# Paired attention scores, rounds of an image pair, and another end of a four-block image kernel

### What is the reference?

```
L0: q = relu(x wq + bq) (8 channels), k = relu(x wk + bk) (8), v = x wv + bv (64)
    x = softmax(q k^T) v + x                       over the 256 tokens of an image
L1: h = group_norm(x, 32 groups) * scale + bias;  q, k, v = h W + b (64 channels each)
    x = x + (softmax(q k^T / 8) v) Wo + bo
L2: 8 heads of 8 channels, each token attends to itself and 6 hexagonal neighbours
    x = layer_norm(x + attention); x = layer_norm(x + relu(x w1^T + b1) w2^T + b2)
L3: 1x1 conv (64 to 128), batch norm, relu; grouped 3x3 conv (32 groups of 4), batch norm, relu;
    1x1 conv (128 to 64); out = relu(conv + x)
```

### What was edited?

- **Scores by pairs.** `kz0` and `kz1` are gone, with their zero fill on POOL. `k0` and `k1` hold the keys of several images together. `scores(p)` does both images of a pair: the products take only the image's own 32 rows (L0) or 64 rows (L1) of the PE array, alternating between the two images, into two of now four score banks. One copy moves the keys: DVE alone for L0, ACT with one activation instead of two for L1.
- **One transpose bank** instead of two (`T_BANK`); transposes(n) waits for the copy of image n - 1.
- **Rounds.** The loops run over rounds u = 1 to 7 of an image pair, each with a fixed order on every engine (diff). The start is written out ahead of them. The L0 values of the second group are projected in round 1.
- **POOL** gets the batch norm constants, w1g, centre_g and b3f, behind its four border turns; the batch norm vectors move from p0 to p2.
- **PE** runs head_sums(2) after the value projections of pairs 2 and 3.
- **End.** conv3(0) stands before conv2's last tap and finish(0) before conv2_out(1). For the second group PE adds the residual itself (`residual3`: a diagonal matrix scale2 times xhat, into the same bank ahead of conv3), and the bias and relu of its two halves are one op on ACT (n = 1) and one on DVE (n = 2). POOL makes only the first x2.

```diff
-        S_BANK = bank[0:3]
-        T_BANK = bank[3:5]
+        S_BANK = bank[0:4]
+        T_BANK = bank[4]
...
+            g.tensor_scalar(bnr[:, :], bn["v"], EPS_BN, None, ALU.add).then_inc(pool_step, 1)
...
+            g.tensor_scalar(w1g[:, :], table["w1T"], col("L2_conv_g1"), None, ALU.mult)
+            g.tensor_scalar(centre_g[:, :], centre, col("L2_conv_g1"), None, ALU.mult)
...
+            queries0(0)
+            exps(0)
+            exps(1)
+            exps(2)
+            queries0(1)
+            exps(3)
+            for u in range(ROUNDS):
+                copy_probT(2 * u)
+                if 0 < u < ROUNDS - 1:
+                    exps(2 * u + 2)
+                if 2 <= u < STEADY:
+                    keys_queries1(u - 2)
+                if u >= STEADY:
+                    keys_queries2(u - STEADY)
+                copy_probT(2 * u + 1)
+                if 0 < u < ROUNDS - 1:
+                    exps(2 * u + 3)
+                if 2 <= u < STEADY:
+                    values1(u - 2)
+                if u >= STEADY:
+                    values2(u - STEADY)
...
+            b, columns = RESULTS[1]
+            act.wait_ge(c3_ps, 2)
+            s.activation(fin[:, columns], b, ACT.Relu, bias=b3f[:, :]).then_inc(fin_act, 1)
+            keys0(0)
+            maxes(0)
+            maxes(1)
+            maxes(2)
+            normalise(0)
+            keys0(1)
+            maxes(3)
+            normalise(1)
+            normalise(2)
+            values0(0)
+            for u in range(1, ROUNDS):
+                if u < ROUNDS - 1:
+                    maxes(2 * u + 2)
+                else:
+                    key_products(0, (0,))
+                normalise(2 * u + 1)
+                residual(u - 1)
+                if u <= PAIRS:
+                    stats(u - 1)
+                if u == 1:
+                    values0(1)
+                if u < ROUNDS - 1:
+                    maxes(2 * u + 3)
+                if u <= PAIRS:
+                    group_variance(u - 1)
+                if u < ROUNDS - 1:
+                    normalise(2 * u + 2)
+                if u == 1:
+                    prepared()
+                if u <= PAIRS:
+                    group_norm(u - 1)
+            key_products(0, (1, 2))
+            key_products(1, (0,))
+            residual(ROUNDS - 1)
+            key_products(1, (1, 2))
...
+                else:
+                    v.tensor_scalar(fin[:, columns], b, b3f[:, :], 0.0, ALU.add, ALU.max).then_inc(fin_dve, 1)
                 for b in range(BLK):
-                    ins = mm(S_BANK[n % 3][:, b * TOK:(b + 1) * TOK], q[:, b * 128:b * 128 + 128], k,
-                             start=True, stop=True)
-                ins.then_inc(scores_ps, 1)
+                    for i in range(2):
+                        own = slice(first + height * i, first + height * i + height)
+                        ins = mm(S_BANK[2 * (p % 2) + i][:, b * TOK:(b + 1) * TOK], q[own, b * 128:b * 128 + 128],
+                                 k[own, :], start=True, stop=True)
+                        if b == BLK - 1:
+                            ins.then_inc(scores_ps, 1)
...
+            project0(0)
+            scores(0)
+            scores(1)
+            project0(1)
+            project0_values(0)
+            transposes(0)
+            scores(2)
+            transposes(1)
+            scores(3)
+            for u in range(1, ROUNDS):
+                transposes(2 * u)
+                attend(u - 1)
+                if u == 1:
+                    project0_values(1)
+                if 2 <= u < STEADY:
+                    project1(u - 2)
+                if u >= STEADY:
+                    project2(u - STEADY, 0)
+                    project2(u - STEADY, 1)
+                transposes(2 * u + 1)
+                if u <= PAIRS:
+                    group_stats(u - 1)
+                if u == 1:
+                    prepare()
+                if 2 <= u < STEADY:
+                    project1_values(u - 2)
+                if u >= STEADY:
+                    project2(u - STEADY, 2)
+                if 2 <= u < STEADY:
+                    scores(u + 2)
+            attend(ROUNDS - 1)
...
+                mm(b, scale2[:, :], xhat[:, 3, columns.start - 512:columns.stop - 512], start=True, stop=False)
...
+                if tap == TAPS - 1:
+                    conv3(0)
                 conv2(1, tap)
-            conv3(0)
+            residual3(1)
+            residual3(2)
             conv3(1)
             conv3(2)
```

More of the change, by code:

```diff
@@ L262, in build @@
         NATT = 2 * IMAGES
-        QK2_SLOTS, V2_SLOTS = (13, 15), (14, 16)
-        L0_BANKS = (bank[6], bank[7], bank[5])
+        ROUNDS = NATT // 2
+        STEADY = 2 + PAIRS
+        L0_BANKS = (bank[6], bank[7])
+        V0_BANKS = (bank[5], bank[7])
         PREP_BANK = bank[5]
@@ L382, in _ @@
             pool.wait_ge(affine_w, 1)
-            for gr in range(GROUPS):
-                pool.wait_ge(xhat_sb, 3 + gr)
-                g.tensor_scalar(x2[:, gr, :], xhat[:, 2 + gr, :], col("L2_conv_g2"), b3f[:, :], ALU.mult, ALU.add)\
-                    .then_inc(x2_ready, 1)
+            g.tensor_scalar(scale2[:, :], ident, col("L2_conv_g2"), None, ALU.mult).then_inc(scale2_ready, 1)
+            pool.wait_ge(xhat_sb, 3)
+            g.tensor_scalar(x2[:, :], xhat[:, 2, :], col("L2_conv_g2"), b3f[:, :], ALU.mult, ALU.add)\
+                .then_inc(x2_ready, 1)
         @block.scalar
@@ L401, in queries0 @@
                 s.activation(q0[:, gr, :], qb[:, 0:TOK], ACT.Relu, bias=col("L0_conv_bq")).then_inc(q0_sb, 1)
-            def keys0(gr):
-                kb = L0_BANKS[1]
-                for n in range(2):
-                    h = slice(32 * n, 32 * n + 32)
-                    s.activation(kz0[h, 4 * gr + n, :], kb[h, 0:TOK], ACT.Relu,
-                                 bias=col("L0_conv_bk")[h]).then_inc(kz0_act, 1)
-            queries0(0)
-            keys0(0)
             def exps(n):
@@ L434, in keys_queries1 @@
                 act.wait_ge(qkv1_ps, 3 * j + 2)
-                for i in range(2):
-                    h = slice(64 * i, 64 * i + 64)
-                    s.activation(kz1[h, 2 * j + i, :], W_BANK[1][h, 0:TOK], ACT.Identity,
-                                 bias=col("L1_conv_bk")[h]).then_inc(k1_sb, 1)
+                s.activation(k1[:, j, :], W_BANK[1][:, 0:TOK], ACT.Identity, bias=col("L1_conv_bk"))\
+                    .then_inc(k1_sb, 1)
             def values1(j):
@@ L785, in finish @@
                 dve.wait_ge(c3_ps, n + 1)
-                dve.wait_ge(x2_ready, 1 + (n > 0))
-                done(v.tensor_tensor(x3[:, columns], b, x2.rearrange("p g n -> p (g n)")[:, columns], ALU.add))
-                v.tensor_scalar(fin[:, columns], x3[:, columns], 0.0, None, ALU.max).then_inc(fin_sb, 1)
+                if n == 0:
+                    dve.wait_ge(x2_ready, 1)
+                    done(v.tensor_tensor(x3[:, columns], b, x2[:, :], ALU.add))
+                    v.tensor_scalar(fin[:, columns], x3[:, columns], 0.0, None, ALU.max).then_inc(fin_dve, 1)
+                else:
+                    v.tensor_scalar(fin[:, columns], b, b3f[:, :], 0.0, ALU.add, ALU.max).then_inc(fin_dve, 1)
             conv_weights()
@@ L799, in _ @@
             conv2_out(0)
+            finish(0)
             conv2_out(1)
-            for n in range(len(RESULTS)):
-                finish(n)
+            finish(2)
         @block.tensor
@@ L1142, in conv2, with residual3 @@
                     ins.then_inc(c2_ps, 1)
+            def residual3(n):
+                b, columns = RESULTS[n]
+                pe.wait_ge((c1_act, c1_dve)[n - 1], 2)
+                pe.wait_ge(scale2_ready, 1)
+                mm(b, scale2[:, :], xhat[:, 3, columns.start - 512:columns.stop - 512], start=True, stop=False)
             def conv3(n):
@@ L1154, in conv3 @@
                     pe.wait_ge(done_sem, n + 2)
-                    ins = mm(b[64 * k:64 * k + 64, :], c3[:, 2 * gr + k, :], c2out[:, gr, k, own], start=True, stop=True)
+                    ins = mm(b[64 * k:64 * k + 64, :], c3[:, 2 * gr + k, :], c2out[:, gr, k, own],
+                             start=n == 0, stop=True)
                 ins.then_inc(c3_ps, 1)
```

229 lines of the change are left out of this document (64 added, 165 removed).

### What does the profiler show before the change?

The page is one execution under the profiler, slowest core; times in us unless marked ns, Lnnn a source line. Parts: engine busy times, 40 slices in busy tenths (PEclk is TensorE's granted clock), DMA queues, the critical chain, the costliest instruction groups (busy, mean ns, idle before and its releaser), DMA issues.

```text
span 115.6 us, 2179 instructions
## 1 busy us (share of the span) xinstructions
PE 105.2 (91%) x804; PEld 64.1 (55%) x804; DVE 73.6 (64%) x190; ACT 55.9 (48%) x145; POOL 32.7 (28%) x38
## 2 busy tenths in 40 slices
PE   4989999899999998979988899999999999899960
PEld 1466957485968686746426379466632222367520
DVE  2057999987888868997895998882252513400382
ACT  2246975679697978684512102005283826200220
POOL 8993000808080830000000086893000020200000
PEclk9999999999999999999999999999999999999999
DMA  3990000000000000000000000000000000000005
GB/s 92 297 364 17 0 0 0 0 6 6 0 0 0 0 0 6 0 0 0 0 6 0 0 3 0 0 6 0 0 0 0 0 0 0 6 0 6 0 0 181
DMA packets 1593, 2.88 MB, mean 25 GB/s; under 512 B 176, under 2 KB 1200, under 8 KB 1584
## 3 DMA queue, kind: packets, MB, share of 16 engines
q1 hardware_dynamic: 1152, 2.08, 5.3%
q10 hardware_dynamic: 432, 0.67, 1.7%
HBM read 2.23 MB, written 0.52 MB: 24 GB/s over the span
## 4 chain that ended last, share of the span: by engine, by line
PE 65%; DVE 12%; ACT 11%; issue 6%; DMA 3%; ACTq 0%; DVEq 0%
PE bank L890 6%; PE quad L860 5%; PE bank L1061 5%; PE quad L1131 5%; PE quad L1036 4%; PE duo L1087 4%; ACT prob L418 4%; PE quad L1100 3%; PE bank L1111 3%; PE duo L981 3%; DMA p<-in_p 3%; PE duo L962 2%; PE duo L1131 2%; ACT probT L425 2%; DVE nmax L592 2%
## 5 line engine op out<-in xcount | busy, mean ns | idle before, releaser
L418 ACT ACTIVATE prob<-quad,nmax 128x256 f32<-128x256 f32 x32 | 14.9, 470 | 6.6 <-DVE nmax L592 6.1
L860 PE MATMUL quad<-kz,q 128*128 128x256 f32 x64 | 16.4, 383 | 0.3 <-ACT kz L407 0.3
L592 DVE TENSOR_REDUCE nmax<-quad 128x2 f32<-128x512 f32 x16 | 11.0, 690 | 5.1 <-PE quad L860 4.9
L860 PEld LDWEIGHTS quad<-kz,q 128*128 128x128 f32 x64 | 11.5, 190 | 2.1 <-issue 0.5
L374 POOL TENSOR_TENSOR avsum<-qkprod 128x384 f32<-128x384 f32 x4 | 4.0, 1000 | 26.0 <-DVE qkprod L729 26.0
L601 DVE TENSOR_SCALAR probn<-prob,rrec 128x256 f32<-128x256 f32 x32 | 9.9, 351 | 0.6
L1131 PE MATMUL quad<-pads,ctaps 32*32 32x512 f32 x144 | 9.2, 595 | 0.0
L1131 PE MATMUL bank<-pads,ctaps 32*32 32x512 f32 x72 | 9.2, 596 | 0.0
L1131 PE MATMUL duo<-pads,ctaps 32*32 32x512 f32 x72 | 8.8, 593 | 0.0
L357 POOL TENSOR_TENSOR grs<-gvar,minus_half 128x1 f32<-128x1 f32 x4 | 2.7, 682 | 20.6 <-DVE gvar L623 20.6
L890 PE MATMUL bank<-probT,v 128*64 128x256 f32 x56 | 7.6, 392 | 1.0 <-ACT probT L425 1.0
(11 more groups left out here) (171 smaller groups left out, 233.5 us busy)
## 6 DMA issues: line engine op xcount, KB each, us to landing
p<-in_p SPq DMA_DIRECT2D x1, 1010.0 KB, 7.2
xT<-in_xT SPq DMA_DIRECT2D x4, 128.0 KB, 4.1
p<-in_p ACTq DMA_DIRECT2D x1, 448.0 KB, 5.2
out_dram<-xT SPq DMA_DIRECT2D x1, 256.0 KB, 2.1
out_dram<-xT SPq DMA_DIRECT2D x2, 128.0 KB, 1.7
pv<-in_pv ACTq DMA_DIRECT2D x1, 128.0 KB, 3.4
p<-in_p ACTq DMA_DIRECT2D x1, 77.0 KB, 3.0
```

Of the source, the lines that this page charges most:

```text
L418: s.activation(prob[:, n % 3, b, :], S_BANK[n % 3][:, b * TOK:(b + 1) * TOK], ACT.Exp, bias=nmax[:, n, b:b + 1], accum_out=rsum[:, n, b:b ...
L592: v.tensor_reduce(nmax[:, n, :], S_BANK[n % 3].rearrange("p (b m) -> p b m", b=BLK), AX.X, ALU.max, negate=True).then_inc(max_ready, 1)
L860: ins = mm(S_BANK[n % 3][:, b * TOK:(b + 1) * TOK], q[:, b * 128:b * 128 + 128], k, start=True, stop=True)
```

### How long did it take before?

| what | us |
|---|---|
| median of 3 runs | 118.19 (117.38 to 118.2) |
| the profiled execution | 117.42 |
| its span | 115.6 |
| PE busy in it | 105.2 (91%) |
| DVE busy | 73.6 (64%) |
| ACT busy | 55.9 (48%) |
| POOL busy | 32.7 (28%) |

### What happened to the run time?

Faster: a run takes 2.8% less time than it did.

The changed kernel takes 114.68 us (median of 4 runs, 113.29 to 114.84) against 117.78 us of the kernel before in the same comparison (4 runs, 117.17 to 118.2): ratio 0.972, 95% interval 0.966 to 0.978. That is 3.1 us less; the forecast was 1.6 us less than the profiled execution of before and 2.0 less than its median. The profiled execution took 114.55 us, span 112.6, against 117.42 and 115.6. The profiled executions also differ in three things that are not steady from one execution to the next (arrival of the inputs, rate of PE at the start, a fall of its clock), so stages are compared inside an execution, from one event to the next.

A forecast was written before the change was run, and what follows sets the result against it. It took DVE, held by POOL's border op, to bound the new rounds, with PE's saving hidden. Terms -0.45 + 1.3 - 1.8 - 0.75 + 0.1 gave -1.6: 115.8 from the profiled 117.42, median put at 116.2, range 111.3 to 118.3.

The forecast's parts named there:

- The round: Rounds of image pairs in attention: DVE's order with POOL's hold makes 6.35 us against 5.91, +1.3 over three rounds.
- hT ends about 0.15 after the border op, however early it is called: DVE's hT waits for POOL's border op in each round, making the round 6.35 us; 5.15 if hT ran at once.
- Rival 1: The border op does not hold hT: rounds of 5.15, four times 1.2 less, total 111.4 us; chance 0.17.
- PE's saving "worth nothing in rounds 2 to 4": Paired scores cut PE's round by 0.66 to 5.0 us, hidden under DVE's 6.35, so no gain there.
- perfect pair: Lower bound for two images' scores side by side on PE: 0.86 us, against 1.72 for two calls; 1.06 taken.
- The start: Up to the first group variance: from 19.50 to 19.05 us, -0.45.
- The end of attention: From the fourth hT to the first projection of image pair 2: 12.2 us instead of 14.0, -1.8.
- Hex: Value projection of pair 2 before the third head sums: first hex exp 0.9 earlier, 0.15 taken back, -0.75 us.
- The tail: End of the kernel: conv3(0) costs before the last tap what it saves behind it, +0.1 us.
- Rival 2: Score tiles do not overlap, 1.72 a pair and a drain: +1.6, total 117.8 us; chance 0.10.
- Rival 3: POOL's border op catches a normalisation on DVE: rounds of 7.4, +4.4 in four rounds, total 120.6 us; chance 0.10.
- Rival 4: The change does little: half of the -1.8 at attention's end is missing, total 117.2 us; chance 0.15.

The follow-up runs named there:

- e12: The kernel before without its four POOL border ops, k2 and v2 zeroed by memset at the start instead: 118.3 us, ratio 1.007.
- e1: The changed kernel without POOL's four border ops, k2 and v2 zeroed at the start instead: 112.84 us, ratio 0.963.
- e2: The changed kernel with every score product over all 128 PE rows, so a pair's products cannot run side by side: 117.85 us, ratio 0.996.
- e3: The changed kernel with head_sums(2) moved back ahead of the value projections of pairs 2 and 3: 115.35 us, ratio 0.973.
- e7: The changed kernel with conv3(0) behind conv2's last tap and finish(0) behind conv2_out(1) again: 114.62 us, ratio 0.974.
- e11: The kernel before with only head_sums(2) moved behind the value projections of pairs 2 and 3: 116.52 us, ratio 0.989.
- e10: The kernel of e9 plus two 256-column products nobody reads, placed in two of PE's waits: 115.56 us, from 112.79 to 117.77.
- e4: The changed kernel with POOL's border op writing the whole tile, 1296 columns instead of 648: 124.7 us in one execution.
- e8: The changed kernel with each 648-column border op split into two POOL ops of 324 columns: 115.08 us in one execution.
- e9: The changed kernel with its four border ops on ACT in the first two rounds instead of POOL: 112.42, 112.87 and 113.18 us, ratio 0.960; profiled execution 525.51.

### Why was the prediction right or wrong?

**Faster, and inside the range; the size was half of what came.** The sum said -1.6, measured is -3.0 in the spans. Its terms missed by -3.5 in the rounds and by +2.1 elsewhere; that the total still fell into the range is partly luck, since the misses have opposite signs.

**The round (wrong, and the step that failed).** The step is the sentence "hT ends about 0.15 after the border op, however early it is called". It rested on two ends. The first was a real hold (0.92 against 0.41 in e12). The later one was chance: 0.42 is hT's own length, and e12, without border ops, has the same 0.41 and the same round. A row was at hand that spoke against it: hT in the third turn took no longer than its length though POOL's op ran beside its first 0.26, so the two border rows did not both agree with an exclusive hold, and an instruction that is held shows that in its duration, not in where it ends. From there I charged four turns with 1.2 each, 4.8 in all. Measured are 0.88 for the four (e1); against the 5.15 of the working the rounds are 0.4 longer in all, mostly by the waits for PE. Together that is the -3.5. The page "SBUF — State Buffer" of the Trainium skill (Who interferes with whom) has the loser blocked for the whole instruction; here gbi ended 0.81 after the start of POOL's 1.91 op, and hT ran inside the op in its own 0.41. The measurement decides: the hold exists, and cost 0.19 a round.

Rival 1 said 5.15 for a round without hold, e1 has 5.22, but not because DVE's slots add up so: DVE is busy for 4.78 of it and waits for PE's statistics, and PE is busy for all of it, where the prediction gave PE 5.0. That the two numbers are this close is in part luck. Rival 1 was still nearest in mechanism, though its 111.4 was 3.3 too low: of that 0.9 are holds in four turns, 0.4 the longer rounds, 0.7 the start, 0.4 attention's end, 0.87 the clock.

**PE's saving "worth nothing in rounds 2 to 4"** (wrong): the round is 5.60 with wide products (e2), 5.42 with pairs, and 5.22 with pairs and no border op. The 1.06 for a pair was right. What the working left out is that PE's products beside a pair grow, so that PE is busy for 5.22 and not 5.0. Whether the 0.20 that 1.06 has over 0.86 is a drain, as the prediction had it, no run shows. At the start the bound was wrong the other way: the products of two pairs in 32-row tiles, in the rows of four images, took 1.19 from start to start (7.53 to 8.72), less than the "perfect pair" of 0.86 twice.

**The start** (+0.26, forecast -0.45): the steps inside it held. From the end of the first projection to the first variance it is 13.25 in before and 12.98 in after; from first scores on, the 12.1 of the working is 12.23. What failed is the anchor: that projection waits for the inputs, and they came 0.53 later in this execution (its end at 6.78 against 6.25). With the same start, e3 has it at 5.43 and e7 at 6.40. So it is scatter between executions, and a forecast made from one profile has it on both sides.

**The end of attention** (-1.4, forecast -1.8): 12.59 instead of 12.2. The prediction built this stage from ACT's work. The chain of after runs on PE alone from 35.60 to 45.54, and PE, to which the working gave about 4.5 in a round, is what bounds the stage there. The prediction also put the meeting of a normalisation with POOL's w1g at "up to 0.8" and took 0. It met w1g (40.94, 0.94 long):

```profile
40.98 1.04 DVE L598 TENSOR_SCALAR probn<-prob,rrec 128x256 f32<-128x256 f32 x2
42.46 0.69 DVE L589 TENSOR_REDUCE nmax<-quad 128x2 f32<-128x512 f32 x1 [0.44 <-PE quad L837]
```

The normalisation took 1.04 instead of 0.62. But it ended at 42.02, PE transposes behind its scores only from 42.36 on, and DVE waits for these scores; and in e1, where the one beside w1g took 0.86, the stage is 12.78, not shorter. So taking 0 was right, and the missing 0.4 is not this hold. No run isolates what it is.

**Hex** (-0.9, forecast -0.75): right in mechanism, and e3 and e11 give 0.91. The 0.15 that I took back for DVE's key products was not lost.

**The clock** (+0.87): not in the sum at all. It is the price of the 1.2 GHz level in the profiled execution, and executions of before show the same mean clock in 11 of 33 cases. That two executions of before lay 0.8 above its profile, which the prediction took as given, fits this, though their clocks are not on record.

**The tail**: right; the order is worth nothing, as e7 shows. What conv3(0) saves behind the last tap it costs before it. The relu by halves on two engines and PE's residual were not tested apart.

**The rivals.** Rival 2 (tiles do not overlap) gave +1.6 over the forecast; wide products cost about 2.8 us over the changed kernel, by the ratios of e2 (0.996) and after (0.972). Rival 3 (a normalisation held in every round) did not happen: N took its 0.62 in the round shown. Rival 4 (half of the gain at attention's end missing) did not come either: 1.4 of 1.8 came.

### What carries over to other kernels?

Judge a hold by durations, an instruction against its own length elsewhere, never by two ends that lie close; one length beside the suspect that is not stretched (here the third hT) speaks against it before any run. When two engines share a hold, price the small op that comes first and the position in the other's instruction, and where a third engine has room, put the work there (0.2 to 0.3 a round here). When two engines come close to the same round, look for the place where one waits for the other, here 0.17 for the statistics, and do not write the other's saving off: paired products gave 0.2 a round here, and up to 0.4 once the hold was gone. And look at the clock of several executions before a difference of 0.9 us is laid to a change.

### What did the runs show of the hardware?

- **DVE beside a POOL op from SBUF.** End of the held one-column op (its own length is 0.22) after the POOL op's start: 0.81 for 648 columns (1.91 long), 3.11 for 1296 (3.57 long). With two ops of 324 it ran free at 0.41 into the pair, and hT, 0.66 into it, was held for 0.17. Ops in the old order that started 0.64 and 0.88 into a 648-column op ran free, one at 1.13 was held for 0.5. Beside a memset of 1296 columns a normalisation took 1.06 longer (e12). So the hold comes and goes within one instruction; its law stays open.
- **Products beside a pair in row tiles.** On PE the values ahead of a pair take 0.62 to the next start instead of 0.53, the transposes behind it 0.59 instead of 0.53 (e2) or 0.44 (before).
- **PE's clock.** It fell to the 0.50 level for 3 to 7 us in some executions and not in others of one kernel (before: mean 0.984 or 0.985 in 11 of 33, about 1.1 us slower). In the profiles it fell 9 to 10.5 us behind the first hex reciprocal in after and seven variants of it, and at 13.1 us in e10. What brings it is not shown.
- **A low rate with a full clock in the row.** The first 16 paired score records took 1.26 in after, e1 and e3, 2.20 in e4 to e8, with a granted clock of 1.00 shown in both; from first scores to first variance 12.23 became 13.18.
- **One execution at a quarter of PE's speed or less.** In the 525.51 us of e9 PE was busy for 99% of the span, its transposes took 1085 ns instead of 280, ACT's copies 597 ns as always, and the mean granted clock reads 1.00. A run of the kernel before took 135.87 once, with a mean clock of 0.757. Neither is explained.
